# Three layers of graph attention on one core: GpSimd's pauses between gathers, every fifth instead of every fourth

## The chip, the cores and the metric

The kernel runs on one core of one Trainium2 chip. The metric is the device time of one execution in microseconds; of several runs the median is taken.

## What is computed

A graph has 6250 nodes with 128 features and 206250 edges, sorted by the node they point to (`dst`). Three layers of graph attention are followed by a node update.

```python
xl = (x @ Wl + bl).reshape(n, heads, outc)
e_feat = leaky_relu(xl[src] + (x @ Wr + br).reshape(n, heads, outc)[dst], 0.2)
logits = einsum('ehc,hc->eh', e_feat, att)
a = segment softmax of logits over dst
out = segment_sum(xl[src] * a[:, :, None], dst)     # then bias, layer norm, relu
```

The layers have 4, 4 and 1 heads. After them comes a residual layer norm, and then a second part: the sums of the edges' 96 attributes by node (gathered along with layer 1), two dense products with a batch norm between them, and a last layer norm.

## The kernel before, in words

**Stages.** Each layer is one stage: first "node rounds" (10 rounds of 640 nodes), which write the tables `xl_tab` (source transforms, rows of 132 f32, that is 528 bytes) and `xr_tab` to device memory, then the edge stage. The edge stage works on 62 items; an item is a chunk of 26 tiles of 128 edges (`TILES = 26`) with a window of 128 destination nodes.

**Groups.** An item's tiles are handled in seven groups of four tiles (the last has two): `GROUPS` is [0..3], [4..7], ..., [20..23], [24, 25], and `NG` is 7.

**Gathers.** GpSimd fetches `xl[src]`: one indirect DMA for each tile takes 128 rows of `xl_tab` into `xl_g[:, q, t, :]` (L654). `xl_g` has two halves, q = 0 and 1, used by items in turn. Before the first tile of a group GpSimd waits until VectorE has made that group's messages of the item two before (`msg_done[g]`, L648), which read the same half. Ahead of every group but the first it also pauses for landings (L651): `most_gathered[g - 1]` must count all tiles of the previous group but its last. Each DMA adds 16 to its counter when it has landed. These pauses stand at t = 4, 8, 12, 16, 20 and 24. The first n - 1 tiles of a group count in `most_gathered[g]`; its last tile counts in `gathered[q][g]`, of which there is one for each half (in the last group both tiles count there).

**The other engines.** For an item that "opens", TensorE spreads the destinations (L704), expands the target transforms with one-hot matrices into PSUM (L716, 12 matmuls a group), and ScalarE makes those one-hot matrices (L877 to L904). VectorE adds the gathered rows to the expanded ones: z, L1156 in `add_transforms`. Ahead of it stand its waits for the product (`expanded[g]`) and for the group's landings (`most_gathered[g]`, then `gathered[q][g]`). Then it makes logits (L1163, L1172 or L1175, L1186). For the item before, which "closes", it makes the segment maxima and the messages (`message`, L1249), and TensorE sums these (L749). The messages of group 0 come in step g = 2, those of groups 1 and 2 in step 3, of 3 and 4 in step 4, of 5 and 6 in step 5. So z of an item and the messages of the item before it alternate on VectorE, and a z that stands still holds up messages, which hold up the gathers of the item after.

**Queues.** The gathers are the only DMAs of GpSimd's queue. The SP queue loads the indices and the other data of an item two items ahead, stores the node states, and in the first stage loads 1248 KB of edge attributes an item (`ea`).

The waits and increments on `spacer` only separate semaphore instructions; nobody waits for it.

Of the kernel before, what the change touches and what calls it, by code (L numbers as in the profile page):

```python
# [40 lines left out]
TILES = 26  # L41
# [4 lines left out]
NO_NODE = 100000  # L46
GROUPS = [range(a, min(a + 4, TILES)) for a in range(0, TILES, 4)]
NG = len(GROUPS)
SUMS_AT = {2: (0,), 3: (1, 2), 4: (3, 4), 5: (5, 6)}
EA_CUTS = (0, 4, 9, 16, TILES)  # L50
LH = TILES * HEADS
# [38 lines left out]
def gnn_program(nc, x, src_t, dst_t, next_t, dst, edge_attr, node_id, Wl, bl, Wr, br, att, c, g, be,  # L90
                u, W1, b1, gamma, beta, W2, b2, out):
    ctx = ExitStack()
    with ctx:
        def sb(name, shape, dt=F32):
            return ctx.enter_context(nc.sbuf_tensor(name, shape, dt))

        def sem(name):
            return ctx.enter_context(nc.semaphore(name))

        def sems(name, n):  # L100
            return [sem(f"{name}{i}") for i in range(n)]

        def scratch(name, shape, dt=F32):
            return nc.dram_tensor(name, shape, dt, kind="Internal").ap()


        xl_tab = scratch("xl_tab", (N_PAD, XW))
# [44 lines left out]
        idx = sb("idx", [P, 2, TILES], I32)  # L152
# [6 lines left out]
        xl_g = sb("xl_g", [P, 2, TILES, XW])  # L159
# [124 lines left out]
        ea_loaded = sems("ea_loaded", 2)  # L284
        state_loaded = sems("state_loaded", 2)
        state_stored = sem("state_stored")
        most_gathered = sems("most_gathered", NG - 1)
        gathered = [sems(f"gathered{q}_", NG) for q in range(2)]
        spacer = sem("spacer")
        negdst_done = sem("negdst_done")  # L290
        flag_done = sems("flag_done", 5)
# [2 lines left out]
        onehotT_done = sem("onehotT_done")  # L294
        onehot_done = sems("onehot_done", NG)
        expanded = sems("expanded", NG)
        z_done = sems("z_done", NG)
        logit_done = sems("logit_done", NG)
        logitT_done = sem("logitT_done")
# [11 lines left out]
        msg_done = sems("msg_done", NG)  # L311
# [90 lines left out]
        def rounds(eng, lags, step):  # L402


            lag = max(lags)

            def steps(i, n):
                step(*[(2 * i + n - a, (n - a) % 2, i + ((n - a) // 2 + 1)) if n >= a and (lag <= n < lag + 2 or n - a < ROUNDS) else None
                       for a in lags])

            pairs = (ROUNDS - lag) // 2
            for n in range(lag):
                steps(0, n)
            with eng.Fori(0, pairs) as i:
                for n in range(lag, lag + 2):
                    steps(i, n)
            for n in range(lag + 2 * pairs, ROUNDS + lag):
                steps(0, n)
# [192 lines left out]
        @block.gpsimd  # L611
        def _(pool):
            pool.memset(ident[:, :], 0.0).then_inc(ident_zero, 1)
            pool.iota(k_col[:, :], [[0, 1]], base=0, channel_multiplier=1,
                      allow_small_or_imprecise_dtypes=True).then_inc(rows_made, 1)
            pool.wait_ge(ident_zero, 1)
            pool.affine_select(out=ident[:, :], in_=ident[:, :], compare_op=ALU.not_equal, fill=1.0, base=0,
                               pattern=[[-1, P]], channel_multiplier=1).then_inc(ident_made, 1)
            pool.wait_ge(table_made, 1)
            pairs = pool.value_load(pairs_i[0:1, 1:2], min_val=MIN_PAIRS, max_val=MAX_PAIRS)  # L620


            def split(stage):
                def step(at):

                    r, q, use = at
                    n = Chain(pool, split_step, (r + stage * ROUNDS) * SPLIT_STEPS)
                    pool.wait_ge(n_first, r + (1 + stage * ROUNDS))
                    pool.sem_inc(spacer, 1)
                    whole, high, middle, low = n_lr[q][:, :, 1, :], *[n_xr[q][:, :, w, :] for w in range(PARTS)]  # L630
                    n.did(pool.tensor_tensor(out=middle, in0=whole, in1=high, op=ALU.subtract))
                    n.link(pool.tensor_tensor(out=n_rest, in0=whole, in1=high, op=ALU.subtract))
                    pool.sem_inc(spacer, 1)
                    n.link(pool.tensor_tensor(out=low, in0=n_rest, in1=middle, op=ALU.subtract))
                    pool.sem_inc(spacer, 1)
                    assert n.n == SPLIT_STEPS, n.n
                return step

            for stage in range(LAYERS):
                rounds(pool, (0,), split(stage))  # L640
                for q in range(2):
                    pool.wait_ge(n_stored[q], stored_value * ((stage + 1) * (ROUNDS // 2) + 1))
                pool.sem_inc(spacer, 1)
                with pool.Fori(0, pairs) as i:
                    for q in range(2):
                        pool.wait_ge(idx_loaded[q], (pairs * stage + i + 1) * 16)
                        for g, tiles in enumerate(GROUPS):
                            pool.wait_ge(msg_done[g], pairs * (2 * stage) + 2 * i + (q + 1))  # L648
                            pool.sem_inc(spacer, 1)
                            if g:  # L650
                                pool.wait_ge(most_gathered[g - 1], (pairs * (2 * stage) + 2 * i + (q + 1)) * (16 * (len(GROUPS[g - 1]) - 1)))  # L651
                                pool.sem_inc(spacer, 1)
                            for t in tiles:
                                pool.indirect_dma_start(xl_g[:, q, t, :], None, xl_tab[:, :],  # L654
                                                        bass.IndirectOffsetOnAxis(idx[:, q, t:t + 1], 0))\
                                    .then_inc(gathered[q][g] if g == NG - 1 or t == tiles[-1] else most_gathered[g], 16)

        @block.tensor
        def _(pe):
# [32 lines left out]
            for stage in range(LAYERS):  # L692
                rounds(pe, (0,), transform(stage))

                def pe_step(opens, closes, begins):
# [48 lines left out]
                    def sums(g):  # L744
                        q, v, use = closes
                        pe.wait_ge(onehot_done[g], v * 2)
                        pe.wait_ge(msg_done[g], v + 2)
                        for t in GROUPS[g]:
                            last = pe.matmul(agg_ps, S[:, q, t, :], msg[:, t, :], start=t == 0, stop=t == TILES - 1)  # L749
                        if g == NG - 1:  # L750
                            last.then_inc(agg_done, 1)
# [3 lines left out]
                    for g in range(NG):  # L755
# [18 lines left out]
                        if closes:  # L774
                            for m in SUMS_AT.get(g - 1, ()):
                                sums(m)
# [225 lines left out]
        def _(dve):  # L1002
# [39 lines left out]
            pairs = dve.value_load(pairs_i[0:1, 1:2], min_val=MIN_PAIRS, max_val=MAX_PAIRS)  # L1042
# [98 lines left out]
            def edge_step(stage, opens, closes, begins):  # L1141
# [6 lines left out]
                def add_transforms(g):  # L1148
                    q, v, use = opens
                    a, n = GROUPS[g][0], len(GROUPS[g])  # L1150
                    dve.wait_ge(expanded[g], v)
                    if g < NG - 1:
                        dve.wait_ge(most_gathered[g], v * (16 * (n - 1)))
                        dve.sem_inc(spacer, 1)
                    dve.wait_ge(gathered[q][g], use * (16 if g < NG - 1 else 16 * n))
                    dve.tensor_tensor(out=z[:, (q + g) % 2, 0:n, :], in0=zp[(q + g) % 2][:, 0:n, :], in1=xl_g[:, q, a:a + n, :],  # L1156
                                      op=ALU.add).then_inc(z_done[g], 1)

# [85 lines left out]
                def message(g):  # L1244
                    q, v, use = closes
                    a, n = GROUPS[g][0], len(GROUPS[g])
                    if g == 0:
                        dve.wait_ge(alpha_done, v)
                    dve.tensor_tensor(out=msg[:, a:a + n, 0:F].rearrange("p t (h f) -> p t h f", h=HEADS),  # L1249
                                      in0=xl_g[:, q, a:a + n, 0:F].rearrange("p t (h f) -> p t h f", h=HEADS),  # L1250
                                      in1=msg[:, a:a + n, M_ALPHA:M_ONE].unsqueeze(3).to_broadcast([P, n, HEADS, F // HEADS]),
                                      op=ALU.mult).then_inc(msg_done[g], 1)
# [34 lines left out]
                for g in range(NG):  # L1287
# [22 lines left out]
                    if closes:  # L1310
                        for m in SUMS_AT.get(g, ()):
                            message(m)
# [137 lines left out]
```

## Time and profile before

| what | value |
|---|---|
| median of 3 runs | 8346.19 us (8321.80 to 8352.75) |
| the profiled execution, its own time | 8312.32 us |
| span of its instructions | 8310.5 us |
| granted TensorE clock, mean share | 0.667 |
| gathers | 4836 (3 stages x 62 items x 26 tiles) |
| DMA traffic, mean over the span | 66 GB/s |

The profiled execution is one run taken by the hardware profiler; its own time is the one to set against its span. A gather's record on GpSimd ends when its descriptors are made; the data land later, which the profile tells by the counters that the landing raises. The idle time ahead of an instruction is put down to what raised the last counter that it waited for; "issue" is a wait that the profile can't put down to anything, "remote" one whose counter rose without an instruction that ended just then.

### The profile page before, as it was taken

The page shows a single profiled execution, that of the slowest core. Times are in us where ns is not written, and L with a number is a line of the kernel's source. Part 1 is how long each engine was busy: PE and PEld are TensorE (multiplying, and loading weights), DVE is VectorE, ACT ScalarE, POOL GpSimd, SP SyncE. Part 2 cuts the span into 40 slices and gives each one's busy share as a digit, 9 for nine tenths or more (in the row PEclk, how much of TensorE's full clock was granted, in tenths as well). Part 3 has the DMA queues.
Part 4 walks back from the last instruction along what each step waited for, and adds up shares of the span by engine and source line. Part 5 has one row for each costly group of instructions (what it writes and reads, how often), then busy time and mean ns, then how long its engine had stood idle before and what let it go on. Part 6 is the DMA issues. An engine that isn't in the chain of part 4 may idle for free.

```text
span 8310.5 us, 124611 instructions
## 1 busy us (share of the span) xinstructions
PE 5151.0 (62%) x35216; PEld 4273.2 (51%) x35216; DVE 4810.1 (58%) x13239; ACT 4458.0 (54%) x10887; POOL 4958.1 (60%) x4933
## 2 busy tenths in 40 slices
PE   5767777777777755555555555555556565655546
PEld 3666666666666444444444444434445444544444
DVE  4555555555555655556556556565656565555556
ACT  3555555555554455556555555545555565555546
POOL 4666666665566366666666666646666666666640
PEclk7677777676776666666666666656666666666666
DMA  4333333333333322222222222232222222222221
GB/s 124 85 85 85 83 82 87 85 78 83 83 84 86 97 52 52 54 55 53 54 54 53 55 54 54 50 92 53 55 54 54 54 54 53 53 52 53 54 52 47
DMA packets 454122, 549.90 MB, mean 66 GB/s; under 512 B 196815, under 2 KB 358549, under 8 KB 446135
## 3 DMA queue, kind: packets, MB, share of 16 engines
q0 software_dynamic: 154752, 327.15, 17.4%
q1 hardware_dynamic: 299319, 222.17, 9.8%
q8 instruction: 20, 0.33, 0.0%
q14 instruction: 31, 0.25, 0.0%
HBM read 491.36 MB, written 57.50 MB: 66 GB/s over the span
## 4 chain that ended last, share of the span: by engine, by line
another core or an unknown queue 22%; DVE 20%; issue 17%; PE 13%; POOL 12%; ACT 11%; DMA 4%; DVEq 0%; POOLq 0%; ACTq 0%; SPq 0%
POOL xl_g L654 12%; PE PS L749 4%; ACT dist L877 4%; DVE z L1156 4%; DMA xl_g<-xl_tab,idx 3%; DVE am L1163 3%; ACT distT L902 3%; DVE msg L1249 3%; PE PS L716 2%; PE PS L742 2%; DVE relu_logit L1172 2%; PE PS L687 2%; ACT ST L904 1%; PE PS L704 1%
## 5 line engine op out<-in xcount | busy, mean ns | idle before, releaser
L654 POOL DMA_INDIRECT xl_g<-xl_tab,idx x4836 | 4821.5, 997 | 2779.5 <-issue 1903.5
L749 PE MATMUL PS<-msg,S 128*128 128x137 f32 x9672 | 1767.3, 347 | 848.5 <-DVE msg L1249 552.6
L902 ACT ACTIVATE distT<-PS,neg_p 128x512 f32<-128x512 f32 x1302 | 846.3, 650 | 2554.7 <-remote 1864.0
L749 PEld LDWEIGHTS PS<-msg,S 128*128 128x128 f32 x9672 | 1591.9, 244 | 975.6 <-issue 896.8
L1156 DVE TENSOR_TENSOR z<-PS,xl_g 128x528 f32<-128x528 f32 x1302 | 863.9, 664 | 2063.1 <-remote 1439.0
L716 PE MATMUL PS<-xr_w,ST 128*128 128x132 bf16 x14508 | 1570.6, 280 | 110.3 <-DVE z L1156 51.0
L877 ACT ACTIVATE dist<-node_row,neg_dst 128x128 f32<-128x128 f32 x4836 | 1534.5, 386 | 0.0
L704 PE MATMUL PS<-rel,sel 26*128 26x128 bf16 x4836 | 657.0, 273 | 1346.7 <-ACT distT L902 800.0
L716 PEld LDWEIGHTS PS<-xr_w,ST 128*128 128x128 bf16 x14508 | 1362.7, 130 | 211.8 <-issue 158.5
L704 PEld LDWEIGHTS PS<-rel,sel 26*128 26x128 bf16 x4836 | 356.5, 113 | 1629.0 <-ACT distT L902 897.8
L1163 DVE SCALAR_TENSOR_TENSOR am<-z,att_relu 128x512 f32<-128x512 f32 x1302 | 852.3, 655 | 6.5
L904 ACT ACTIVATE ST<-distT 128x512 bf16<-128x512 f32 x1302 | 780.3, 599 | 41.5
L880 ACT ACTIVATE S<-dist 128x512 f32<-128x512 f32 x1302 | 780.4, 599 | 41.2
L1249 DVE TENSOR_TENSOR msg<-xl_g,msg 128x512 f32<-128x512 f32 x1302 | 791.4, 642 | 0.6 <-ACT msg L914 0.6
L742 PE MATMUL PS<-ea,S 128*128 128x96 f32 x3224 | 629.3, 369 | 15.7 <-issue 15.4
L742 PEld LDWEIGHTS PS<-ea,S 128*128 128x128 f32 x3224 | 586.9, 277 | 44.1 <-issue 39.1
L1172 DVE TENSOR_REDUCE relu_logit<-am 128x16 f32<-128x512 f32 x868 | 554.3, 639 | 17.1
L730 PE MATMUL PS<-ones,carry 1*104 1x1 f32 x372 | 91.2, 312 | 568.1 <-issue 310.4
L730 PEld LDWEIGHTS PS<-ones,carry 1*104 1x104 f32 x372 | 75.8, 261 | 611.3 <-issue 326.9
L914 ACT ACTIVATE msg<-shifted 128x104 f32<-128x104 f32 x186 | 56.7, 305 | 584.7 <-DVE shifted L1239 346.0
L1218 DVE TENSOR_TENSOR_SCAN open_max<-through_pen,PS 1x104 f32<-1x104 f32 x186 | 66.2, 356 | 493.1 <-remote 474.5
L1175 DVE TENSOR_REDUCE relu_logit<-am 128x4 f32<-128x512 f32 x434 | 277.2, 639 | 8.5
(202 smaller groups left out, 4226.8 us busy)
## 6 DMA issues: line engine op xcount, KB each, us to landing
xl_g<-xl_tab,idx POOLq DMA_INDIRECT x4836
ea<-edge_attr SPq DMA_DIRECT2D x62, 1248.0 KB
xr_w<-xr_tab SPq DMA_DIRECT2D x186, 99.0 KB
xr_tab<-S SPq DMA_DIRECT2D x30, 495.0 KB, 3.8
dst_r<-dst SPq DMA_DIRECT2D x744, 13.0 KB
node_row<-node_id SPq DMA_DIRECT2D x186, 64.0 KB
xl_tab<-xl_g SPq DMA_DIRECT2D x30, 330.0 KB, 3.8
st_old<-state SPq DMA_DIRECT2D x124, 68.0 KB
```

What stands on the lines that cost most here:

```text
L654: pool.indirect_dma_start(xl_g[:, q, t, :], None, xl_tab[:, :], bass.IndirectOffsetOnAxis(idx[:, q, t:t + 1], 0))\
L704: last = pe.matmul(spread_ps[:, n * P:(n + 1) * P], sel[:, t, :], rel[:, q, :], start=True, stop=True)
L716: last = pe.matmul(zp[(q + g) % 2][:, n, :], ST[:, t, :], xr_w[:, q, w, :], start=w == 0, stop=w == PARTS - 1)
L742: pe.matmul(ea_ps, S[:, q, t, :], ea[:, q, t, :], start=t == 0, stop=t == TILES - 1)
L749: last = pe.matmul(agg_ps, S[:, q, t, :], msg[:, t, :], start=t == 0, stop=t == TILES - 1)
L877: last = act.activation(dist[:, (q + g) % 2, m, :], node_row[:, q, :], ACT.Abs, bias=neg_dst[:, q, t:t + 1])
L880: act.activation(S[:, q, GROUPS[g][0]:GROUPS[g][0] + n, :], dist[:, (q + g) % 2, 0:n, :], ACT.Relu, bias=1.0, scale=-1.0)\
L902: act.activation(distT[:, (q + g) % 2, 0:n], spread_ps[:, 0:n], ACT.Abs, bias=neg_p[:, 0:1]).then_inc(spread_read, 1)
L904: act.activation(ST[:, GROUPS[g][0]:GROUPS[g][-1] + 1, :].rearrange("p t n -> p (t n)"), distT[:, (q + g) % 2, 0:n], ACT.Relu, bias=1.0, s ...
L1156: dve.tensor_tensor(out=z[:, (q + g) % 2, 0:n, :], in0=zp[(q + g) % 2][:, 0:n, :], in1=xl_g[:, q, a:a + n, :], op=ALU.add).then_inc(z_done ...
L1163: dve.scalar_tensor_tensor(am[:, (q + g) % 2, 0:n, :], z[:, (q + g) % 2, 0:n, 0:F], 0.0, att_relu[:, stage, :].unsqueeze(1).to_broadcast([ ...
L1249: dve.tensor_tensor(out=msg[:, a:a + n, 0:F].rearrange("p t (h f) -> p t h f", h=HEADS), in0=xl_g[:, q, a:a + n, 0:F].rearrange("p t (h f) ...
```

## The change

The pauses stand ahead of every fifth gather of an item: t = 5, 10, 15, 20 and 25 (`PAUSES`). The 26 tiles are cut into ten sets, at each pause's reach and at each group's end: [0..3], [4..7], [8], [9..11], [12, 13], [14, 15], [16..18], [19], [20..23], [24, 25]. Each of the first nine sets has one counter; the last has one for each half. A pause at t waits for the sets whose last tile is at most t - 2 and hasn't been waited for by an earlier pause: one set at t = 5, two at each of the others. VectorE waits for all sets of its group: one set in groups 0, 1, 5 and 6, two in groups 2, 3 and 4. At t = 20 the pause stands ahead of the wait for messages. The number and the order of the gathers are as before.

```diff
+PACE = 5
+PAUSES = range(PACE, TILES, PACE)
+STEPS = sorted({PACE * b - 1 for b in range(1, len(PAUSES) + 1)} | {g[-1] + 1 for g in GROUPS})
+SETS = [range(a, b) for a, b in zip([0] + STEPS[:-1], STEPS)]
+SET_OF = [m for m, tiles in enumerate(SETS) for t in tiles]
+PAUSE_FOR = {t: [m for m, tiles in enumerate(SETS) if max(t - PACE - 1, 0) <= tiles[-1] < t - 1] for t in PAUSES}
...
-        most_gathered = sems("most_gathered", NG - 1)
-        gathered = [sems(f"gathered{q}_", NG) for q in range(2)]
+        gathered = sems("gathered", len(SETS) - 1)
+        last_gathered = sems("last_gathered", 2)
...
-                        for g, tiles in enumerate(GROUPS):
-                            pool.wait_ge(msg_done[g], pairs * (2 * stage) + 2 * i + (q + 1))
-                            pool.sem_inc(spacer, 1)
-                            if g:
-                                pool.wait_ge(most_gathered[g - 1], (pairs * (2 * stage) + 2 * i + (q + 1)) * (16 * (len(GROUPS[g - 1]) - 1)))
+                        v = pairs * (2 * stage) + 2 * i + (q + 1)
+                        for t in range(TILES):
+                            for m in PAUSE_FOR.get(t, ()):
+                                pool.wait_ge(gathered[m], v * (16 * len(SETS[m])))
                                 pool.sem_inc(spacer, 1)
-                            for t in tiles:
-                                pool.indirect_dma_start(xl_g[:, q, t, :], None, xl_tab[:, :],
-                                                        bass.IndirectOffsetOnAxis(idx[:, q, t:t + 1], 0))\
-                                    .then_inc(gathered[q][g] if g == NG - 1 or t == tiles[-1] else most_gathered[g], 16)
+                            if t % 4 == 0:
+                                pool.wait_ge(msg_done[t // 4], v)
+                                pool.sem_inc(spacer, 1)
+                            pool.indirect_dma_start(xl_g[:, q, t, :], None, xl_tab[:, :],
+                                                    bass.IndirectOffsetOnAxis(idx[:, q, t:t + 1], 0))\
+                                .then_inc(last_gathered[q] if SET_OF[t] == len(SETS) - 1 else gathered[SET_OF[t]], 16)
...
                     if g < NG - 1:
-                        dve.wait_ge(most_gathered[g], v * (16 * (n - 1)))
-                        dve.sem_inc(spacer, 1)
-                    dve.wait_ge(gathered[q][g], use * (16 if g < NG - 1 else 16 * n))
+                        for m in sorted({SET_OF[t] for t in GROUPS[g]}):
+                            dve.wait_ge(gathered[m], v * (16 * len(SETS[m])))
+                            dve.sem_inc(spacer, 1)
+                    else:
+                        dve.wait_ge(last_gathered[q], use * (16 * n))
```

## Rows read from the trace of the kernel before

**Rows 1.** The page: span, busy time by engine, and the gathers' group of instructions.

```profile
span 8310.5 us, 124611 instructions
...
PE 5151.0 (62%) x35216; PEld 4273.2 (51%) x35216; DVE 4810.1 (58%) x13239; ACT 4458.0 (54%) x10887; POOL 4958.1 (60%) x4933
...
L654 POOL DMA_INDIRECT xl_g<-xl_tab,idx x4836 | 4821.5, 997 | 2779.5 <-issue 1903.5
```

**Rows 2.** The page: the chain that ended last, by engine and by line.

```profile
another core or an unknown queue 22%; DVE 20%; issue 17%; PE 13%; POOL 12%; ACT 11%; DMA 4%; DVEq 0%; POOLq 0%; ACTq 0%; SPq 0%
POOL xl_g L654 12%; PE PS L749 4%; ACT dist L877 4%; DVE z L1156 4%; DMA xl_g<-xl_tab,idx 3%; DVE am L1163 3%; ACT distT L902 3%; DVE msg L1249 3%; PE PS L716 2%; PE PS L742 2%; DVE relu_logit L1172 2%; PE PS L687 2%; ACT ST L904 1%; PE PS L704 1%
```

**Rows 3.** Windows from first to last gather of each stage; columns in the first line.

```profile
core 0: us, PE busy (x) PEld busy (x) DVE busy (x) ACT busy (x) POOL busy (x), PEclk, DMA share, GB/s
133.00:2745.00 2612.00, 1887.23 (x13350) 1664.44 (x13351) 1457.33 (x4151) 1363.78 (x3328) 1610.05 (x1612) 0.70 0.32 84
2902.00:5389.00 2487.00, 1379.33 (x10115) 1148.37 (x10116) 1435.65 (x4011) 1386.43 (x3336) 1604.02 (x1612) 0.66 0.24 54
5551.00:8039.00 2488.00, 1410.78 (x10136) 1174.88 (x10137) 1440.60 (x4016) 1387.37 (x3340) 1607.40 (x1612) 0.64 0.24 54
```

**Rows 4.** Timeline of GpSimd, second stage, tiles 24, 25, then 0 to 8.

```profile
start us, us, engine line op out<-in xcount [idle before <-releaser]
5028.40 1.50 POOL L654 DMA_INDIRECT xl_g<-xl_tab,idx  x1 [1.09 <-DMA xl_g<-xl_tab,idx]
5030.21 0.95 POOL L654 DMA_INDIRECT xl_g<-xl_tab,idx  x1 [0.30 <-issue]
5031.46 0.95 POOL L654 DMA_INDIRECT xl_g<-xl_tab,idx  x1 [0.30 <-issue]
...
5035.44 0.94 POOL L654 DMA_INDIRECT xl_g<-xl_tab,idx  x1 [0.30 <-issue]
5037.59 0.94 POOL L654 DMA_INDIRECT xl_g<-xl_tab,idx  x1 [1.21 <-DMA xl_g<-xl_tab,idx]
...
5043.53 0.99 POOL L654 DMA_INDIRECT xl_g<-xl_tab,idx  x1 [1.24 <-DMA xl_g<-xl_tab,idx]
```

**Rows 5.** All gathers (L654): durations, and what ended GpSimd's idle time ahead of them.

```profile
L654 POOL DMA_INDIRECT xl_g<-xl_tab,idx x4836: 942/947/2236, 133.1 to 8036.6; - x194
...
  DMA xl_g<-xl_tab,idx: 724.7, 504
  DVE msg L1249: 150.1, 42
```

**Rows 6.** The z additions (L1156): what ended VectorE's idle time ahead of them (us, times).

```profile
  remote: 1439.0, 448
  DMA xl_g<-xl_tab,idx: 376.6, 164
  PE PS L716: 160.6, 127
  issue: 85.1, 61
```

**Rows 7.** Timeline of all engines, third stage, around a z of group 5.

```profile
7310.23 0.95 POOL L654 DMA_INDIRECT xl_g<-xl_tab,idx  x1 [0.30 <-issue]
...
7330.23 0.90 PE L716 MATMUL PS<-xr_w,ST 128*128 128x132 bf16 x6
...
7332.50 0.71 DVE L1156 TENSOR_TENSOR z<-PS,xl_g 128x528 f32<-128x528 f32 x1 [7.62 <-remote]
```

**Rows 8.** Timeline of GpSimd: gathers behind a message, first and last over 0.6 us.

```profile
673.89 0.95 POOL L654 DMA_INDIRECT xl_g<-xl_tab,idx  x1 [4.99 <-DVE msg L1249]
...
970.17 0.95 POOL L654 DMA_INDIRECT xl_g<-xl_tab,idx  x1 [1.32 <-DVE msg L1249]
...
6909.10 1.36 POOL L654 DMA_INDIRECT xl_g<-xl_tab,idx  x1 [4.27 <-DVE msg L1249]
...
7233.29 1.35 POOL L654 DMA_INDIRECT xl_g<-xl_tab,idx  x1 [9.61 <-DVE msg L1249]
...
7643.54 1.34 POOL L654 DMA_INDIRECT xl_g<-xl_tab,idx  x1 [8.78 <-DVE msg L1249]
```

**Rows 9.** Timeline of GpSimd, first stage: a pause with a late landing.

```profile
2423.38 0.95 POOL L654 DMA_INDIRECT xl_g<-xl_tab,idx  x1 [4.03 <-DMA xl_g<-xl_tab,idx]
```

**Rows 10.** Timeline of VectorE: z additions behind a landing, first and last.

```profile
143.15 0.71 DVE L1156 TENSOR_TENSOR z<-PS,xl_g 128x528 f32<-128x528 f32 x1 [8.71 <-DMA xl_g<-xl_tab,idx]
...
7963.29 0.43 DVE L1156 TENSOR_TENSOR z<-PS,xl_g 128x264 f32<-128x264 f32 x1 [0.79 <-DMA xl_g<-xl_tab,idx]
```

**Rows 11.** Timeline of VectorE and GpSimd, second stage: a long gather.

```profile
5065.48 1.27 DVE L1249 TENSOR_TENSOR msg<-xl_g,msg 128x512 f32<-128x512 f32 x2
5065.69 1.90 POOL L654 DMA_INDIRECT xl_g<-xl_tab,idx  x1 [0.30 <-issue]
```

**Rows 12.** The chain, first stage, in order of time: start, length, what.

```profile
2397.76 0.37 issue
2398.14 0.76 issue
2398.90 0.95 POOL xl_g L654
...
2417.15 5.43 DMA xl_g<-xl_tab,idx
2422.62 0.76 issue
2423.38 0.95 POOL xl_g L654
```

## The prediction, made before the changed kernel had run

> **What bounds the kernel now.** I read the page's busy shares first, then the three edge stages in the windows, then GpSimd's own timeline, and last the waits on both sides of the gathers.
>
> No engine is full: TensorE has 62% of the span, GpSimd 60%, VectorE 58%, ScalarE 54% [rows 1]. The chain that ended last is spread as thinly: GpSimd 12%, landings 3% beside it, VectorE 20%, and 22% with a releaser that the profile can't name [rows 2]. So the shares alone don't say what a pause is worth.
>
> The edge stages hold nearly everything: 2612, 2487 and 2488 us, together 7587 of the 8310.5 [rows 3]. The other 723.5 us (setup, node rounds, the end) have no gathers and are left as they are. Each stage works off 62 items (1612 gathers of 26), so an item takes 2487/62 = 40.1 us in the second stage. GpSimd is busy for 1604.0/62 = 25.9 us of that. Its idle time looks regular: inside a run of gathers each follows the last by 0.30 us, and ahead of every pause it is 1.09, 1.21 or 1.24 us [rows 4]. 20 x 0.30 + 6 x 1.18 = 13.1 us, with the busy 25.9 that is 39.0 of the 40.1. The gather queue therefore runs almost without a break, and it stops for something other than a landing seldom: for a message 42 times, 150.1 us in the whole run [rows 5].
>
> That is half of the picture. If GpSimd were the whole bound, VectorE would wait for a landing in front of nearly every z. Of the 1302 z additions 164 do, 376.6 us in all; 448 others wait 1439.0 us for "remote", 127 wait 160.6 us for TensorE's L716 [rows 6]. I read "remote" as TensorE's product whose signal came later than the record of its matmuls: the z at 7332.50 had stood 7.62 us, its item's last gather had been issued at 7310.23, and six matmuls of L716 at 7330.23 were TensorE's last work before it [rows 7]. In such stretches the other engines fall behind, the two halves of xl_g are full, and GpSimd stops at tile 0 for a message [rows 8]. So the two sides take turns, and the saving of one counts only in its own turns.
>
> **The change, part by part.** *The pauses.* Six an item (t = 4, 8, 12, 16, 20, 24) become five (t = 5, 10, 15, 20, 25). What each asks for does not change: all gathers but the newest one issued. Before, t = 4 asks for tiles 0 to 2 with 3 just issued; after, t = 5 asks for 0 to 3 with 4 just issued. A pause should thus cost what it costs now: (1.09 + 1.21 + 1.24)/3 = 1.18 us, less the 0.30 that stands there anyway, 0.88 us [rows 4]. One fewer in each of 3 x 62 items: 186 x 0.88 = 164 us of GpSimd's time. A check with the totals: GpSimd's idle ahead of gathers is 2779.5 us [rows 1]; less 4836 x 0.30 and the message stops it leaves some 1190 us for 1116 pauses, 1.07 each. The surplus over 0.88 is the late landings of the first stage, such as 4.03 us [rows 9]; a late transfer is met by whichever pause follows it, so I count nothing for it.
>
> *What of it reaches the end.* The upper end is 164. The lower is by the chain: GpSimd's 12% are 997 us, some 1000 gathers of 0.997 us, 21% of 4836 [rows 1, 2]; a fifth of the pauses lie on the path, 34 us. For a value between them I took GpSimd's stops for messages that are longer than 0.6 us (33, first and last in [rows 8]) as places where its lead is used up. They cut the stages into 36 stretches. Within one, GpSimd gains 0.88 us an item, and no more comes out than VectorE waits for landings there (all 164 waits, first and last in [rows 10]). From 6909.1 to 7233.3 there are 8 items, 7.0 us of saving and 4.2 us of waiting: 4.2 count. From 673.9 to 970.2 nothing waits for a landing: 0. From the first gather to 673.9 there are 13 items and 72 us of waiting: 11.3 count. The lesser of the two, added up, is 38, 38 and 44 us: 120. Not all of a wait that a landing ended would go with it, since TensorE's product may have come just before; by the waits whose ender is named the landing has 376.6/(376.6 + 160.6) = 0.70 [rows 6]. 0.70 x 120 = 84 us, about half of the 164.
>
> *More counters.* Four of the five pauses now ask for two counters, and at t = 20 the message wait comes behind the landing. The first counter of the two is older and full by then. The last wait's restart grows by the few instructions behind it at t = 20: between nothing (the two waits ahead of tile 0 leave its gap at 0.30) and 0.30, one ordinary gap [rows 4]. I take 0.10, nearer the row with nothing: 186 x 0.10 x 0.5 = 10 us.
>
> *VectorE's waits* fall from 13 to 10 an item. They stand ahead of z, where the engine idles 1439.0 + 376.6 + 160.6 + 85.1 = 2061 us anyway [rows 6]: nothing, and without that cover some hundredths of a microsecond each. Every gather, its transfer and GpSimd's queue order stay; SP's queue is not touched. Behind a pause on GpSimd stand only later gathers, and what waits for those is z.
>
> The sum: 84 - 10 = 74 us. The profiled execution took 8312.3 us and would take 8238; it lies 34 us below the median of the runs, 8346.2. On the median: 8346.2 - 74 = 8272.
>
> *A rule against it.* A gather takes 0.947 us at the median, 0.997 on average and up to 2.24 [rows 1, 5]; one of 1.90 us began while VectorE ran two message multiplies from SBUF [rows 11]. The Trainium skill's page "SBUF — State Buffer", section "SBUF: two separate sides", says that VectorE and GpSimd share one pair of ports as an exclusive lock, against GpSimd for some VectorE operations. By it the time won would meet such multiplies as well, at the present excess of 0.050/0.947 = 5% an estimated 4 us of the 74. I leave that out of the sum; the rest doesn't need it.
>
> **The rivals.** *All of it comes through* (GpSimd is the bound throughout): 8346 - 164 = 8182. For it: 39.0 of 40.1 us. Against: only 164 of 1302 z wait for a landing.
>
> *The other engines take it back.* A faster GpSimd fills both halves of xl_g sooner and stops longer at tile 0; its wait for messages, 150.1 us, grows by nearly what the pauses lose. For it: 1439.0 us of "remote" against 376.6 for landings. What remains is between 0 and the chain's 34 us; with the middle, 17, the time is 8329.
>
> *The change doesn't do what it says:* with longer runs, the landing asked for is later, and five pauses of 1.36 cost what six of 1.18 did: 8346. Against: the pause at 5037.59 follows a run of six gathers and is 1.21, that at 5043.53 follows four and is 1.24 [rows 4]. The restart takes the same 0.76 us behind a late landing as behind a prompt one [rows 12].
>
> *Slower:* a second counter costs a restart of its own. Place: the four pauses with two counters. Price: up to 0.76 us each, the stretch of "issue" between a landing and the next gather on the chain [rows 12]. 4 x 0.76 - 0.88 = 2.2 us an item longer, 402 us, of which between a half and all reaches the end; with three quarters, 8346 + 300 = 8646. It decides from 0.22 us a counter, where the saving is gone. Against: the gather of tile 0 stands behind two counters, both full, and keeps its 0.30 [rows 4].
>
> **How the numbers follow.** A measurement here tells about 0.5%, 42 us, from no change. Forecast 0.57, all of it 0.09, taken back 0.22, no saving 0.04, slower 0.08 (nothing measured speaks for it, but no present pause has two counters not yet full). The forecast's own range is 8346 - 120 to 8346 - 34, 8226 to 8312; of its 0.57, 0.04 stays within 0.5%. With 0.09 of the full gain and 0.02 of the third case, faster has 0.64; same 0.04 + 0.20 + 0.04 = 0.28; slower 0.08. From 8195 to 8350 the range takes in all but the slower case and the full gain's far end.
>
> **What would show it.** Right: five gaps of about 1.2 us an item at t = 5, 10, 15, 20, 25 and 0.30 at the former places; GpSimd's idle ahead of gathers down by some 100 to 160 us; landing waits of z well under 376.6 us; message stops somewhat over 150.1 us. The second rival shows as message stops up by over 100 us with the stages as long as before, the fourth as gaps of 1.5 us or more at t = 10, 15, 20 and 25 alone. The forecast is wrong if z waits as much for landings as now, or if gaps at the five pauses differ from 1.18 by over 0.2 us.

## The result, and the profile after

The changed kernel takes 9109.92 us (median of 10 runs, 9065.26 to 9199.25) against 8345.99 us before (10 runs): a ratio of 1.0917, 95% interval 1.0876 to 1.0957. It is 764 us slower, where 74 us faster was forecast. The profiled execution took 9103.01 us, its span is 9101.2.

The page of the changed kernel (span, busy time, the gathers' group, the chain by engine):

```profile
span 9101.2 us, 126655 instructions
...
PE 5061.9 (56%) x35216; PEld 4171.6 (46%) x35216; DVE 4802.8 (53%) x13239; ACT 4457.2 (49%) x10887; POOL 4904.4 (54%) x4933
...
another core or an unknown queue 36%; ACT 19%; DVE 17%; PE 15%; issue 11%; POOL 1%; DMA 1%; DVEq 1%; ACTq 0%; SPq 0%; POOLq 0%
...
L663 POOL DMA_INDIRECT xl_g<-xl_tab,idx x4836 | 4767.3, 986 | 3611.4 <-issue 1854.5
```

Every engine does the same work as in [rows 1], in nearly the same busy time (TensorE 89 us less, GpSimd 54 us less, the others within 8); all of the 791 us between the spans is standing still. GpSimd's share of the chain fell from 12% [rows 2] to 1%: the pauses no longer lie on the path. What can't be named rose from 22% to 36%. The waits of the changed kernel say who stands still (engine, tile and line, what it waited for: us in total, times, longest):

```profile
ACT distT L911 <- remote: 2923.6, 439, 22.6
...
DVE z L1167 <- remote: 1697.2, 397, 15.9
POOL xl_g L663 <- DVE msg L1260: 1283.9, 171, 18.1
POOL xl_g L663 <- DMA xl_g<-xl_tab,idx: 472.9, 403, 5.0
...
DVE z L1167 <- DMA xl_g<-xl_tab,idx: 75.2, 25, 8.8
```

The row of before that answers to the first:

```profile
ACT distT L902 <- remote: 1864.0, 382, 16.3
```

Three readings. VectorE hardly waits for gathers any more: 75.2 us against 376.6 [rows 6]. GpSimd waits for messages 1283.9 us against 150.1 [rows 5], 171 times, 155 of them at tile 0. And both "remote" waits shown grew, ScalarE's by 1060 us, that of VectorE's z by 258. All rows with that releaser, these and the smaller ones (such as `open_max`), belong to instructions that read a product of TensorE; no instruction of TensorE has one. So "remote" is TensorE's signal that comes late. Signals of the other two engines don't: of 7536 of VectorE's and 4048 of ScalarE's in the changed kernel one each rose more than 0.3 us after its instruction's end, of 3249 of TensorE's 1870. The windows from first to last gather of each stage:

```profile
core 0: us, PE busy (x) PEld busy (x) DVE busy (x) ACT busy (x) POOL busy (x), PEclk, DMA share, GB/s
133.00:3040.00 2907.00, 1889.70 (x13301) 1647.56 (x13302) 1452.93 (x4142) 1358.47 (x3315) 1583.61 (x1612) 0.68 0.29 75
3195.00:5955.00 2760.00, 1341.27 (x10139) 1108.85 (x10140) 1435.72 (x4016) 1387.43 (x3340) 1593.32 (x1613) 0.65 0.22 49
6117.00:8837.00 2720.00, 1357.66 (x10183) 1130.54 (x10184) 1443.09 (x4038) 1395.30 (x3360) 1591.79 (x1612) 0.65 0.22 49
```

The stages grew by 295, 273 and 232 us over [rows 3], 800 together; TensorE's busy time in them is at most 53 us shorter, and its granted clock hardly differs (0.68, 0.65, 0.65 against 0.70, 0.66, 0.64). How the lateness looks stands in the timeline of all engines of the changed kernel, second stage, with GpSimd's gathers at the pauses:

```profile
4772.97 0.60 PE L713 MATMUL PS<-rel,sel 26*128 26x128 bf16 x4 [3.44 <-issue]
...
4773.81 1.53 PE L725 MATMUL PS<-xr_w,ST 128*128 128x132 bf16 x12
...
4775.57 0.94 POOL L663 DMA_INDIRECT xl_g<-xl_tab,idx  x1 [0.30 <-issue]
...
4777.90 0.94 POOL L663 DMA_INDIRECT xl_g<-xl_tab,idx  x1 [1.38 <-issue]
4777.98 0.69 ACT L911 ACTIVATE distT<-PS,neg_p 128x512 f32<-128x512 f32 x1 [4.31 <-remote]
...
4781.12 0.55 PE L736 MATMUL PS<-ident,run_down 104*1 104x104 f32 x2
...
4785.05 0.95 POOL L663 DMA_INDIRECT xl_g<-xl_tab,idx  x1 [1.21 <-issue]
...
4785.53 0.71 DVE L1167 TENSOR_TENSOR z<-PS,xl_g 128x528 f32<-128x528 f32 x1 [6.08 <-remote]
...
4788.29 1.28 ACT L911 ACT_TABLE_LOAD   x1 [8.95 <-remote]
...
4792.12 0.95 POOL L663 DMA_INDIRECT xl_g<-xl_tab,idx  x1 [1.12 <-issue]
...
4794.14 0.36 DVE L1229 TENSOR_TENSOR_SCAN open_max<-through_pen,PS 1x104 f32<-1x104 f32 x1 [6.39 <-remote]
...
4796.06 1.50 PE L725 MATMUL PS<-xr_w,ST 128*128 128x132 bf16 x12
...
4798.17 0.70 DVE L1167 TENSOR_TENSOR z<-PS,xl_g 128x528 f32<-128x528 f32 x1
...
4800.60 0.68 DVE L1260 TENSOR_TENSOR msg<-xl_g,msg 128x512 f32<-128x512 f32 x1
...
4802.10 1.34 POOL L663 DMA_INDIRECT xl_g<-xl_tab,idx  x1 [9.03 <-DVE msg L1260]
```

TensorE's L713 ended by its record at 4773.57, but ScalarE could use the product at 4777.98, just behind GpSimd's pause (4776.51 to 4777.90). L725 ended at 4775.34; its z began at 4785.53, just behind the next pause. L736 ended at 4781.67; `open_max` began at 4794.14, once GpSimd stood still from 4793.07 on. In that stop L725 ended at 4797.56 and z followed 0.61 us later. The stop itself lasts until a message is made (4801.28): TensorE's late products made VectorE late, VectorE the messages, and these GpSimd. The stop then lets TensorE through. Not every late signal waits for a break: the one behind the table load at 4788.29 rose at 4788.20, in the middle of a run of gathers, 8.9 us after the end of its matmul.

The lag of a signal is the time from the end of its matmul, by the record, to the next rise of its counter; 285 of TensorE's 3534 signals have no rise on record before the next matmul's that raises the same counter, and are left out. Counted over the gathers' stretches, by GpSimd's busy share in the 4 us before the matmul's end: below 0.3, no signal of the changed kernel came more than 0.3 us late; from 0.65 on, over nine in ten did.

Where the 1865 late ones rose: 740 while GpSimd stood still for over 0.5 us (449 in pauses, 291 in stops), 334 during the first gather behind a pause, and 791 inside a run of gathers. For each microsecond that a late signal was outstanding, 0.13 rose inside a run, 0.23 in a pause or the gather behind it, and 1.08 in a stop. So a run of gathers slows TensorE's signals down and a break speeds them up; neither is all or nothing.

### The profile page after: what moved, and what is told of

Same layout as the page of the kernel before. It is cut to its first block, busy times and chain, and to the rows that moved or that the text cites. A ratio compares the mean times of both kernels' runs of the same rounds, so it can differ in the third digit from the quotient of the medians.

```text
span 9101.2 us, 126655 instructions
## 1 busy us (share of the span) xinstructions
PE 5061.9 (56%) x35216; PEld 4171.6 (46%) x35216; DVE 4802.8 (53%) x13239; ACT 4457.2 (49%) x10887; POOL 4904.4 (54%) x4933
## 4 chain that ended last, share of the span: by engine, by line
another core or an unknown queue 36%; ACT 19%; DVE 17%; PE 15%; issue 11%; POOL 1%; DMA 1%; DVEq 1%; ACTq 0%; SPq 0%; POOLq 0%
ACT dist L886 7%; ACT distT L911 4%; DVE z L1167 4%; PE PS L751 3%; PE PS L725 3%; DVE am L1174 2%; ACT ST L913 2%; PE PS L758 2%; ACT S L889 2%; PE PS L696 2%; PE PS L713 2%; DVE msg L1260 1%; POOL xl_g L663 1%; DVE relu_logit L1183 1%
## 5 line engine op out<-in xcount | busy, mean ns | idle before, releaser
L663 POOL DMA_INDIRECT xl_g<-xl_tab,idx x4836 | 4767.3, 986 | 3611.4 <-issue 1854.5
L911 ACT ACTIVATE distT<-PS,neg_p 128x512 f32<-128x512 f32 x1302 | 846.6, 650 | 3341.6 <-remote 2923.6
L758 PE MATMUL PS<-msg,S 128*128 128x137 f32 x9672 | 1654.7, 330 | 761.3 <-DVE msg L1260 513.4
L758 PEld LDWEIGHTS PS<-msg,S 128*128 128x128 f32 x9672 | 1485.5, 229 | 887.7 <-issue 775.0
L713 PE MATMUL PS<-rel,sel 26*128 26x128 bf16 x4836 | 667.5, 276 | 1937.3 <-ACT distT L911 1167.4
L725 PE MATMUL PS<-xr_w,ST 128*128 128x132 bf16 x14508 | 1592.5, 283 | 102.5 <-issue 66.8
L725 PEld LDWEIGHTS PS<-xr_w,ST 128*128 128x128 bf16 x14508 | 1375.5, 131 | 206.5 <-issue 161.6
L713 PEld LDWEIGHTS PS<-rel,sel 26*128 26x128 bf16 x4836 | 362.4, 115 | 2219.9 <-ACT distT L911 1277.8
L739 PE MATMUL PS<-ones,carry 1*104 1x1 f32 x372 | 89.9, 308 | 969.7 <-DVE carry L1234 564.3
L751 PEld LDWEIGHTS PS<-ea,S 128*128 128x128 f32 x3224 | 566.7, 268 | 54.1 <-issue 48.0
```

The costliest lines, as they stand in the source:

```text
L713: last = pe.matmul(spread_ps[:, n * P:(n + 1) * P], sel[:, t, :], rel[:, q, :], start=True, stop=True)
L725: last = pe.matmul(zp[(q + g) % 2][:, n, :], ST[:, t, :], xr_w[:, q, w, :], start=w == 0, stop=w == PARTS - 1)
L751: pe.matmul(ea_ps, S[:, q, t, :], ea[:, q, t, :], start=t == 0, stop=t == TILES - 1)
L911: act.activation(distT[:, (q + g) % 2, 0:n], spread_ps[:, 0:n], ACT.Abs, bias=neg_p[:, 0:1]).then_inc(spread_read, 1)
```

## The experiments

The theory: while GpSimd issues indexed gathers one after another, TensorE's results are held back; in a break of GpSimd's gathers they come through (more quickly, by the count above). Rivals: the new counters or moved waits cost the time; the pauses' places off the group boundaries do; the gathers' bytes do; it is the waiting for landings, not the quiet, that counts. Of the twelve kernels, p3, p4, p8 and p12 ran beside a kernel before of 8135.2 us; fill, half, none and direct beside one of 8335.23; long5, long8, p4half and fill2 beside one of 8139.51. So ratios to the kernel before beside them are compared, with 95% intervals; its trace was taken only where it takes some 8340 us.

**How many pauses.** The changed kernel with one number other: a pause ahead of every third, fourth, eighth or twelfth gather, with the counters cut by the same rule.

```diff
-PACE = 5
+PACE = 3      # p3; 4 in p4, 8 in p8, 12 in p12
```

p3, expected: 

> PACE = 3: eight pauses an item, runs of three. GpSimd's own time an item is then 25.9 + 18 x 0.30 + 8 x 1.18 = 40.7 us against 39.0 with six. Theory: TensorE is less late than before and GpSimd becomes the bound, 8350 to 8700 us, with GpSimd's message stops near nothing. Rival 1: 9100 us or more, for it has the most counters. Rival 2: 9000 or more, as most pauses lie off the boundaries.

p4, expected: 

> The changed kernel's counters and loop, with PACE = 4: pauses at t = 4, 8, ..., 24 again, six an item, but twelve sets of tiles and up to two counters a pause. Theory (TensorE's results come late while gathers follow one another, and a pause lets them through): as the kernel before, 8290 to 8420 us. Rival 1 (the extra counters and moved waits cost the time): 9000 us or more. Rival 2 (pauses off the group boundaries cost it): as before.

p8, expected: 

> PACE = 8: three pauses an item, at t = 8, 16, 24, all on group boundaries, few counters. Theory: slower than with five pauses, 9500 to 10500 us, GpSimd's message stops far over 1284 us. Rival 1: 9100 or less. Rival 2: 8200 to 8400.

p12, expected: 

> PACE = 12: two pauses an item, at t = 12 and 24, both on group boundaries. Theory: slower again than with three. Rival 1: 9100 or less. Rival 2: 8100 to 8400.

Measured: 1.0386 [1.0356, 1.0416], 1.0028 [1.0015, 1.0042], 1.1567 [1.1517, 1.1618] and 1.2300 [1.2257, 1.2343]. With p4 the new code has the old spacing, and the loss is gone: the counters and the moved waits cost at most some 0.4%. p8's pauses all stand on group boundaries, and it is slower than the changed kernel: the places are not it. The waits of p8:

```profile
ACT distT L911 <- remote: 2897.5, 319, 24.5
DVE z L1167 <- remote: 2069.1, 408, 22.4
...
POOL xl_g L663 <- DVE msg L1260: 1881.8, 191, 20.8
```

Of p12, and the chain of p4:

```profile
POOL xl_g L663 <- DVE msg L1260: 2700.9, 210, 29.1
```

```profile
POOL 49%; issue 35%; DMA 8%; PE 4%; DVE 2%; POOLq 1%; ACT 1%; SPq 0%; DVEq 0%; ACTq 0%
```

The rarer the pauses, the longer the stops for messages. At p4 and p3 it is the other way round: the chain is GpSimd's, and more pauses cost time.

**Does TensorE need the gathers to be late?** none leaves out all gathers and the waits for them (`xl_g` is set to zero once). direct leaves out the indexing: plain DMAs of GpSimd's queue take 128 successive rows of the table, with the same bytes, counters and pauses.

```diff
-                            pool.indirect_dma_start(xl_g[:, q, t, :], None, xl_tab[:, :],
-                                                    bass.IndirectOffsetOnAxis(idx[:, q, t:t + 1], 0))\
+                            pool.dma_start(xl_g[:, q, t, :], xl_tab[t * P:(t + 1) * P, :])\
```

none, expected: 

> The changed kernel without any gather and without VectorE's waits for them (xl_g holds what was set or left there, so the edges' source rows are left out). If the gathers hold TensorE: its results are never late, items take 25 to 30 us as the quickest ones before did (25.3), 5400 to 6400 us in all. If TensorE is late of its own accord (clock, order of work): items of 37 to 40 us stay, 7600 to 8200 us.

direct, expected: 

> The changed kernel with a plain DMA from GpSimd of 128 rows that lie together (rows 128 t to 128 t + 127 of the table) in place of each indexed gather: the same bytes into the same tiles, the same counters and pauses, but no indices are read (the source rows are not the reference's). If it is the indexed gather's instruction on GpSimd that holds TensorE, and a plain one is as long there: 1.06 to 1.12 of before; if a plain one takes GpSimd less time: below 1.00, and TensorE is less late. If the bytes hold it: as late as in the changed kernel, 1.06 or more.

Measured: 0.6611 [0.6576, 0.6645] and 0.6630 [0.6597, 0.6663]. Neither trace has one wait for "remote". The wait of distT in none, then in direct, and two rows of GpSimd's timeline in direct (one z item's worth of five DMAs in one piece, then the pause):

```profile
ACT distT L901 <- PE PS L703: 353.4, 263, 14.3
```

```profile
ACT distT L910 <- PE PS L712: 398.8, 254, 14.1
```

```profile
4759.29 2.64 POOL L663 DMA_DIRECT2D xl_g<-xl_tab  x5 [0.20 <-issue]
4763.65 2.66 POOL L663 DMA_DIRECT2D xl_g<-xl_tab  x5 [1.72 <-DMA xl_g<-xl_tab]
```

The compute side by itself needs some 5500 us. TensorE's granted clock is higher there, 0.808 and 0.801 on average against 0.657 in the changed kernel, and its busy time falls from 5061.9 to 4323.3 and 4355.0 us; that is some 700 of the 3600 us between the spans, so the clock is not the main part. Neither the 327 MB that land, nor their counters, nor a GpSimd that makes DMAs back to back (five in 2.64 us) holds TensorE. What is left is the indexed gather: its longer stay on GpSimd (0.947 us against 0.534 at the median), the indices it reads or the scattered rows it fetches. These three were not separated.

**Fewer bytes.** The gathers take 264 bytes a row; half of each row is left out. half has five pauses an item, p4half six.

```diff
-                            pool.indirect_dma_start(xl_g[:, q, t, :], None, xl_tab[:, :],
+                            pool.indirect_dma_start(xl_g[:, q, t, 0:XW // 2], None, xl_tab.rearrange("n (a f) -> (n a) f", a=2),
```

half, expected: 

> The changed kernel with gathers of half rows: 264 bytes for each of the 128 indices in place of 528, from the table seen as rows of 66 (half of each tile's columns is left as it was set at the start, so the output is another). As many gathers, indices and landings, half the bytes. If GpSimd's making of the gathers holds TensorE: the changed kernel's time, a ratio of 1.06 to 1.12 to before. If the bytes that arrive hold it: about half of the loss is gone, 1.00 to 1.05.

p4half, expected: 

> Six pauses an item (every fourth gather), but each gather takes 264 bytes a row: it leaves out half of each row, the other half keeps what was set at the start. Landings come sooner, so the pauses should be some 0.1 us shorter than the 1.24 us of the full rows. Theory: shorter quiet, TensorE later, so slower than the 1.003 of the full rows: 1.02 to 1.08, with stops for messages over 200 us. Rival (GpSimd or the bytes are what counts): pauses 6 x 0.1 us shorter an item and half the bytes: 0.97 to 1.00.

Measured: half 1.1441 [1.1361, 1.1521], above both expected ranges and slower than the changed kernel at half the bytes; its waits:

```profile
ACT distT L911 <- remote: 3109.8, 456, 28.9
DVE z L1168 <- remote: 2081.8, 451, 16.0
POOL xl_g L663 <- DVE msg L1261: 1738.8, 186, 18.8
```

So the bytes are not what makes TensorE late. What the timeline shows as changed is the pause: its median in the second stage is 1.09 us against 1.17. That suggested that the length of the quiet counts, and that 0.5 us an item less of it costs more than it saves. p4half measured 1.0005 [0.9989, 1.0020], where the theory expected 1.02 or more: its pauses are shorter than p4's (1.17 against 1.23 us) and TensorE is later (z waits 1001.8 us for "remote" against 532.8, 895.8 for landings against 1619.5), but what TensorE loses and what GpSimd saves seem to be about equal with six pauses. That is a reading after the fact; no further run tested it.

**A break without a landing.** p12, with a memset on GpSimd ahead of tiles 4, 8, 16 and 20, which asks for no landing and whose result nobody reads.

```diff
+                            if t in (4, 8, 16, 20):
+                                pool.wait_ge(filler_done, v * 4)
+                                pool.sem_inc(spacer, 1)
+                                pool.memset(filler[:, (4, 8, 16, 20).index(t), :], 0.0).then_inc(filler_done, 1)
```

In fill it is 128x512, in fill2 128x1024 (two buffers in turn).

fill, expected: 

> The kernel of PACE = 12 (pauses at t = 12 and 24) with a memset of GpSimd's on a tile of its own (128 x 512 f32) ahead of the gathers t = 4, 8, 16 and 20: between these gathers GpSimd works, doesn't wait, and asks for no landing. If TensorE is held by gathers that follow one another and any break between them lets it through: near PACE = 4, a ratio of 1.00 to 1.06 to the kernel before. If GpSimd has to stand still, or the landings have to be waited for: near PACE = 12, a ratio of 1.15 to 1.25.

fill2, expected: 

> Two pauses for landings an item (tiles 12, 24) and four breaks with a memset of 128x1024 on GpSimd (tiles 4, 8, 16, 20) that asks for no landing. The memset should take about 1.08 us, so a break between two gathers is about 1.25 us, as long as a pause for a landing; with 128x512 the break was 0.70 us and the time 1.093. Theory (the time without an indexed gather counts, whatever GpSimd does in it): 1.00 to 1.04, stops for messages under 500 us (1437 with the short break). Rival (it is the asking for landings that counts, and the memset only delays): 1.09 to 1.13.

Measured: fill 1.0928 [1.0865, 1.0991], between the two ranges that were expected of it, fill2 0.9948 [0.9923, 0.9974], just below the theory's range, with message stops of 89.9 us. GpSimd's timeline of fill, then of fill2 (with a pause for a landing behind the memset's set):

```profile
4758.63 0.96 POOL L670 DMA_INDIRECT xl_g<-xl_tab,idx  x1 [0.30 <-issue]
4759.58 0.55 POOL L666 MEMSET filler<- 128x512 f32 x1
4760.30 1.90 POOL L670 DMA_INDIRECT xl_g<-xl_tab,idx  x1 [0.16 <-issue]
```

```profile
4757.82 0.94 POOL L670 DMA_INDIRECT xl_g<-xl_tab,idx  x1 [0.30 <-issue]
4758.75 0.98 POOL L666 MEMSET filler<- 128x1024 f32 x1
4759.89 0.95 POOL L670 DMA_INDIRECT xl_g<-xl_tab,idx  x1 [0.16 <-issue]
```

Against p12, a break of 0.71 us (4759.59 to 4760.30) gives back part, one of 1.13 us (4758.76 to 4759.89) everything. GpSimd is not idle in it and no landing is asked for: it is the time without an indexed gather that counts. fill missed because it was thought of as a break or none, and its length was not in the expectation.

**Longer pauses.** The pauses ask for the newest gather too; five of them in long5 (the last one as before), three in long8 (`PACE = 8`, with a set ending at every pause). The diff is that of long5.

```diff
-STEPS = sorted({PACE * b - 1 for b in range(1, len(PAUSES) + 1)} | {g[-1] + 1 for g in GROUPS})
+STEPS = sorted({t for t in PAUSES if t < GROUPS[-1][0]} | {g[-1] + 1 for g in GROUPS})
...
-... if max(t - PACE - 1, 0) <= tiles[-1] < t - 1] for t in PAUSES}
+... if max(t - PACE, 0) <= tiles[-1] < t] for t in PAUSES}
```

long5, expected: 

> The changed kernel, but the pauses at tiles 5, 10, 15 and 20 ask for the newest gather as well, so each should last some 2.4 us (1.2 us as now, plus the 1.25 us from one gather to the next) in place of 1.2. Theory (indexed gathers issued one after another hold TensorE's results back, quiet lets them through): TensorE catches up in each pause; stops for messages fall from 1284 us to under 500, distT's wait for remote from 2924 us to under 1900, and GpSimd sets the pace: 26 x 0.99 + 4 x 2.4 + 1.2 + 20 x 0.30 = 42.5 us an item, 1.04 to 1.07 times before. Rival (fewer pauses cost through something else, the length of the quiet has no part in it): messages and TensorE as in the changed kernel, the longer pauses on top or swallowed by the message stops: 1.09 to 1.15.

long8, expected: 

> Three pauses an item (tiles 8, 16, 24) as in the run that measured 1.157, but each asks for the newest gather too and lasts some 2.4 us. Theory: longer quiet lets more of TensorE through, so it is faster than with the short pauses although GpSimd waits longer: 1.06 to 1.14, message stops under 1200 us (1882 with the short ones). Rival (length has no part): the time of 1.157 or up to 3 x 1.2 us x 186 = 670 us more, 1.15 to 1.24.

Measured: 1.0742 [1.0719, 1.0764] and 1.0255 [1.0227, 1.0282]. The waits of long5, and a pause and the waits of long8:

```profile
POOL xl_g L663 <- DMA xl_g<-xl_tab,idx: 2046.9, 926, 5.2
...
ACT distT L911 <- remote: 248.0, 83, 4.7
```

```profile
4768.25 0.94 POOL L663 DMA_INDIRECT xl_g<-xl_tab,idx  x1 [0.30 <-issue]
4771.65 0.94 POOL L663 DMA_INDIRECT xl_g<-xl_tab,idx  x1 [2.45 <-issue]
```

```profile
DVE z L1167 <- remote: 1420.2, 361, 7.9
...
ACT distT L911 <- remote: 1018.9, 230, 8.7
...
POOL xl_g L663 <- DVE msg L1260: 16.5, 9, 2.7
```

In long8 GpSimd pauses twice as long as in p8 in the same three places, and 1.157 becomes 1.026, below even the theory's range of 1.06 to 1.14: the stops for messages go from 1881.8 to 16.5 us. That fits no theory in which the pause only delays. long5 is a little above its range of 1.04 to 1.07, but its message stops are gone and ScalarE's "remote" wait fell from 2923.6 to 248.0 us; GpSimd alone sets its pace (43.1 us an item against 42.5 expected).

Both sides of the exchange, worked out from GpSimd's timeline of the second stage (us an item; a break is a pause or a memset, the stop is the mean idle time ahead of tile 0, which is 0.30 where no message is waited for):

| kernel | breaks, median us | sum of breaks | stop at tile 0 | item | ratio |
|---|---|---|---|---|---|
| p3 | 8 x 1.14 | 9.35 | 0.30 | 40.6 | 1.039 |
| p4 | 6 x 1.23 | 7.22 | 0.30 | 39.6 | 1.003 |
| before | 6 x 1.15 | 7.09 | 1.03 | 40.1 | 1 |
| p4half | 6 x 1.17 | 6.86 | 0.44 | 39.3 | 1.001 |
| fill2 | 6 x 1.13 | 6.82 | 0.66 | 39.2 | 0.995 |
| after | 5 x 1.17 | 5.98 | 6.66 | 44.5 | 1.092 |
| fill | 6 x 0.70 | 5.92 | 5.71 | 43.6 | 1.093 |
| half | 5 x 1.09 | 5.50 | 8.62 | 45.8 | 1.144 |
| p8 | 3 x 1.24 | 3.74 | 10.29 | 46.7 | 1.157 |
| p12 | 2 x 1.26 | 2.53 | 13.97 | 49.2 | 1.230 |
| long8 | 3 x 2.50 | 7.51 | 0.30 | 40.2 | 1.026 |
| long5 | 5 x 2.42 | 11.06 | 0.30 | 43.1 | 1.074 |

Before, after, fill and half ran where the kernel before takes some 8340 us, the others where it takes some 8140, so across these two groups only the ratios compare. The sum decides more than the count: with 6.8 us or more of breaks an item the stop is at most 1.03 us, with 6.0 or less at least 5.7. fill2 is the only version under the kernel before, by 0.5%, at the edge of what can be told apart.

## Why the prediction was wrong

*Right.* The pauses stand where they were forecast, and cost what was forecast: medians of 1.14 to 1.20 us, 1.26 to 1.29 at t = 20, where 0.10 more was taken for the message counter behind the landing; 0.30 at the former places. A second counter has no restart of its own, so the rival of the slower side missed in its mechanism. GpSimd's idle time ahead of gathers without the message stops fell from 2779.5 - 150.1 = 2629 to 3611.4 - 1283.9 = 2328 us, by 302: more than the 164 of the pauses, probably because fewer of them meet a late landing (the waits put down to landings fell by 252 us). So the saving that the sum began with is there in full. z's waits for landings fell to 75.2 us, as forecast, but by luck: the sum took it that VectorE gets its rows sooner, while z now stood longer for TensorE's product. Neither sign that was named for a wrong forecast came, since both look at GpSimd and the landings, not at TensorE.

*The step that failed* is the one that called "remote" "TensorE's product whose signal came later than the record of its matmuls" and let it stand as a property of the other side: "the two sides take turns, and the saving of one counts only in its own turns". The same assumption stands behind "Behind a pause on GpSimd stand only later gathers, and what waits for those is z". That needs a compute side whose readiness does not depend on the gathers. It depends on them: none and direct have no such wait, the changed kernel has more than before, and long5 next to none on ScalarE. The sum has no term for what a pause gives to TensorE. In the second stage an item lost 1.11 us of breaks (7.09 to 5.98) and got 5.63 us more of stop (1.03 to 6.66); the difference, 4.5, is the 4.4 us by which it grew. At t = 0 "somewhat over 150.1 us" was forecast, and it was 1283.9.

*The rivals.* "The other engines take it back" named the place, the stop at tile 0, but bounded it by the saving: in it GpSimd fills both halves of `xl_g` sooner and waits for a compute side of unchanged pace. The compute side got slower, so 764 us were lost, not 164 taken back. The trace of before held the sign, and the prediction looked at the wrong matmuls: the six matmuls at 7330.23 in [rows 7] made the product of the item's last group, which has two tiles. The product that the z at 7332.50 waited for was done, by TensorE's record, at 7320.90:

```profile
7320.68 0.22 PE L716 MATMUL PS<-xr_w,ST 128*128 128x132 bf16 x1 [0.76 <-issue]
```

Its counter rose at 7332.34, 11.4 us later. In the whole kernel before, 65% of TensorE's signals came more than 0.3 us late, and half of them more than 1.5 us; why, and next to what, was the question to ask.

*The rule that was weighed* was about the wrong engine. Gathers of the changed kernel take 986 ns on average against 997 [rows 1], so VectorE's multiplies did not cost GpSimd more than before. The Trainium skill's page "SBUF — State Buffer", section "SBUF: two separate sides", also says that TensorE never waits on anyone at its ports. By it a conflict there would not be the cause. The traces show that readers of TensorE's products waited thousands of microseconds while indexed gathers ran; where on the way from TensorE's matmul to its signal the time goes, no run here shows.

## What to carry to other kernels

A pause can be worth more to another engine than it costs its own: before a wait is thinned out, look at when the "remote" waits of the other engines end, and whether they end sooner inside it or just behind it. In a kernel where GpSimd issues indexed gathers beside TensorE work, treat the breaks between gathers as a budget (here about 7 us an item of 40), and test it from both sides, with fewer breaks and with longer ones. A saving that is bounded by "at worst nothing comes through" needs a reason why the waiting side can't get slower.

## What the runs showed of the hardware

TensorE's signals come late while GpSimd issues indexed gathers with 0.30 us between them: in the changed kernel, with GpSimd busy 0.65 to 0.72 of the 4 us before, the median lag was 5.3 us, in p12 some 8 us, in the kernel before 2.5 us; with GpSimd busy less than 0.3 of them it is 0.01 us. Plain DMAs of GpSimd's queue with the same bytes, at the same busy share, have a lag of 0.01 us. VectorE's and ScalarE's signals are not late beside the gathers (0.01 us at the median). Breaks of 0.71 us gave back part of the time, breaks of 1.13 us all of it. Without indexed gathers, and so without the lateness, the compute side takes 0.66 of the time, which is far more than any spacing of the pauses tried here brings. Whether TensorE's matmuls themselves are late (the ends in the records are modelled) or only their signals stays open, and so does which part of the indexed gather holds them.
